# The routed layer's gelu output is stored feature-major inside each token tile

## The chip, the cores and the metric

One core of one Trainium2 chip runs the whole program. The metric is device time in microseconds, the median over runs of the same kernel. The profile is one execution of it; its engines are PE (TensorE matmuls), PEld (TensorE weight loads, which overlap the matmuls), DVE (VectorE), ACT (ScalarE), POOL (GpSimd) and SP (the queue that issues transfers).

## The reference, cut to what matters

Four layers follow one another on x of 64 x 64 x 128 floats: attention, a routed layer, attention, a second feed-forward layer. The change lies in the first routed layer. It regroups 4096 rows of 128 into 512 tokens of 1024 features; all arithmetic is float32 unless a table is split into bfloat16 parts.

```python
def kmoe(x_flat, W_router, A, B, scale, bias, d_in1, d_in2, d_out1, d_out2, top_k):
    logits = x_flat @ W_router.T
    vals, idx = jax.lax.top_k(logits, top_k)
    probs = jax.nn.softmax(vals, axis=-1)
    xs = x_flat.reshape(-1, d_in1, d_in2)
    Ag = A[idx]
    Bg = B[idx]
    Y = jnp.einsum('nkoi,nij,nkpj->nkop', Ag, xs, Bg)
    out = jnp.einsum('nkop,nk->nop', Y, probs).reshape(-1, d_out1 * d_out2)
    return out * scale + bias
x_flat = x.reshape(-1, D1 * D2)
h = kmoe(x_flat, W_up, A_up, B_up, scale_up, bias_up, D1, D2, F1, F2, TOP_K)
h = jax.nn.gelu(h, approximate=False)
y = kmoe(h, W_down, A_down, B_down, scale_down, bias_down, F1, F2, D1, D2, TOP_K)
```

Each token takes 2 of 64 experts. The up call turns 32 x 32 into 64 x 64 (4096 hidden features); the down call routes on those 4096 features and turns them back into 32 x 32.

## The kernel before, in words

The five engines each have a program written out by hand; semaphores tie them together. Sixteen hidden tokens make a "row" of 128 rows of x; a **tile** t (32 of them) holds 16 tokens. In the text below a tile's 512 hidden columns are 8 blocks m (one per token pair) of 64 features c, and the 128 partitions hold two tokens times 64 features of the other axis.

The stages that matter here, in order of time:

- **Up products** (about 169 to 246 us). For each tile PE makes a first product (L1291, from `x_bd`) and the second product of the tile before (L1305, from `t_bd`); DVE multiplies the first by the route's probabilities (L951, two instructions a tile) and then adds the bias to the second and stores it as `h_all` (L959, the **up add**, one instruction a tile, 128 x 512); ACT applies gelu to `h_all` in place (L666).
- **Down router** (246 to 302 us). PE multiplies all of `h_all` with the router table `wd_bd`, accumulating over the 64 features c in one bank: 64 matmuls of 128 x 128 weights with 256 moving columns (L1316, the **router read**). Each is recorded as two **passes** (128 records). `h_all` is the moving operand. Meanwhile ACT, DVE and POOL split the down tables into three bfloat16 parts. Then the scores are transposed and the two best experts picked (L1322 to L1344), and PE gathers the chosen tables (L1370).
- **Down products** (323 to 431 us), in four blocks k of 8 tiles. A block gathers the tables of its tiles; then for each tile PE makes the product **d1** (L1391: 8 matmuls, 16 passes; `h_all` is here the stationary operand, loaded as 64 weight columns for each pass, and `a_bd` moves 128 columns), DVE multiplies it by the probabilities (L1012, two instructions), PE makes the product **d2** (L1411, 32 passes), and DVE transposes it out of the bank (L1022). PE's program order is d1(t+1), d2(t), d1(t+2), d2(t+1): d2(t) waits for DVE's L1012 of tile t, and DVE's L1012 of tile t+1 waits for d1(t+1). In the last block two steps of the next attention layer are interleaved, on PE and on DVE, after the third and the sixth tile.

`banks` is the PSUM tensor of eight banks; `region_h`, `region_a`, `region_t`, `region_x`, `region_r` and `shared` are SBUF; `h_all` is all of `region_h`, `a_bd` and `wd_bd` lie in `region_a`. The trace writes an instruction's operands as out<-in.

The layout of one tile of `h_all` is `t * 512 + m * 64 + c` before. So the router read takes, for one c, every 64th float, and d1 takes a run of 64 floats for one m.

Of the kernel before, what the change touches and what calls it, by code (L numbers as in the profile page):

```python
# [23 lines left out]
ALU = mybir.AluOpType  # L24
# [21 lines left out]
def spread(ap, axis, n):  # L46

    u = ap.unsqueeze(axis)
    shape = list(u.shape)
    shape[axis] = n  # L50
    return u.broadcast_to(shape)


def flamingo_kernel(nc, x_in, ctx_in, consts, gates, rows, cols, attn_w, w_up_router, w_down_router,
                    a_up, b_up, a_down, b_down, bias_up, bias_down, wi_t, wo_t, wg_a, lora_b, out):
    with ExitStack() as ctx:  # L56
        def sb(name, n, dt=F32, p=128):
            return ctx.enter_context(nc.sbuf_tensor(name, [p, n], dt))

        def sem(name):  # L60
            return ctx.enter_context(nc.semaphore(name))

        banks = ctx.enter_context(nc.psum_tensor("banks", [128, 8, 512], F32))
# [9 lines left out]
        gate = sb("gate", 6)  # L73
# [8 lines left out]
        bup = sb("bup", 64)  # L82
# [39 lines left out]
        def ctx_ring(L, k):  # L122
# [30 lines left out]
        h_all = region_h  # L153
# [15 lines left out]
        wd_bd = a_bd = region_a[:, 0:8192]  # L169
# [54 lines left out]
        xbd_ready, s1_pe, tbd_ready, s2_pe, hb_ready, h_ready = (  # L224
            sem("xbd_ready"), sem("s1_pe"), sem("tbd_ready"), sem("s2_pe"), sem("hb_ready"), sem("h_ready"))
# [544 lines left out]
        def _(dve):  # L770
# [151 lines left out]
            for x in range(2):  # L922
                ins = dve.tensor_copy(prb_up[:, x * 128:(x + 1) * 128].rearrange("p (k s i) -> p k s i", k=2, s=2),
                                      spread(prq[:, :, x, :], 3, 32))
# [18 lines left out]
            for j in range(TILES + 1):  # L943
                t = j
                if t < TILES:
                    dve.wait_ge(s1_pe, t + 1)
                    if t >= 2:
                        dve.wait_ge(s2_pe, t - 1)
                    for k in range(2):
                        part = slice(64 * k, 64 * k + 64)  # L950
                        ins = dve.tensor_tensor(  # L951
                            t_bd(t).rearrange("p (m k c) -> p m k c", m=8, k=2)[part, :, k, :],
                            banks[part, t % 3, :].rearrange("p (m c) -> p m c", m=8),
                            spread(prob[part, t * 8:(t + 1) * 8], 2, 64), ALU.mult)
                    ins.then_inc(tbd_ready, 1)
                t = j - 1
                if t >= 0:
                    dve.wait_ge(s2_pe, t + 1)
                    dve.scalar_tensor_tensor(  # L959
                        h_all[:, t * 512:(t + 1) * 512].rearrange("p (m c) -> p m c", c=64),  # L960
                        banks[:, 3 + t % 3, :].rearrange("p (m c) -> p m c", c=64), gate[:, 4:5],
                        spread(bup[:, :], 1, 8), ALU.mult, ALU.add).then_inc(hb_ready, 1)


            for part in range(2):
# [20 lines left out]
            for k in range(4):  # L986
# [17 lines left out]
                for j in range(9):  # L1004
                    t = 8 * k + j
                    if j < 8:
# [3 lines left out]
                        for c in range(2):  # L1010
                            part = slice(64 * c, 64 * c + 64)
                            ins = dve.tensor_tensor(  # L1012
                                u_bd(t).rearrange("p (m c o) -> p m c o", m=16, c=2)[part, :, c, :],
                                banks[part, 4 + t % 2, :].rearrange("p (m o) -> p m o", m=16),
                                spread(prob[part, t * 16:(t + 1) * 16], 2, 32), ALU.mult)
                        ins.then_inc(ubd_ready, 1)
                    t = 8 * k + j - 1
# [106 lines left out]
        def _(pe):  # L1124
# [113 lines left out]
            for q in range(4):  # L1238
                ins = pe.transpose(banks[:, 3, q * 64:(q + 1) * 64], logT_up[:, q * 128:(q + 1) * 128], ident[0:64, 0:64])
# [7 lines left out]
            for k in range(2):  # L1247
                for s in range(2):
                    for x in range(2):
                        c = (s * 2 + x) * 128  # L1250
                        ins = pe.matmul(banks[:, 4 + k, c:c + 128], oh[:, k, x, s, :],
                                        ident_b[:, :], start=True, stop=True)
            ins.then_inc(ru["oh_pe"], 1)
            pe.wait_ge(ru["prb"], 1)
            for x in range(2):
                ins = pe.matmul(banks[:, 6, x * 128:(x + 1) * 128], prb_up[:, x * 128:(x + 1) * 128], ident,
                                start=True, stop=True)
# [8 lines left out]
            for u in range(32):  # L1266
# [3 lines left out]
                for ci in range(4):  # L1270
                    col = 4 * (u % 16) + ci
                    for g in range(4):
# [3 lines left out]
                        ins = pe.matmul(o, up_lo[tb][:, col * 32:(col + 1) * 32], rhs, start=False, stop=True)  # L1276
                ins.then_inc(g_pe, 1)
            for j in range(TILES + 1):
                t = j
# [4 lines left out]
                if t < TILES:  # L1284
# [4 lines left out]
                    for k in range(2):  # L1289
                        for m in range(8):  # L1290
                            ins = pe.matmul(banks[64 * k:64 * k + 64, t % 3, m * 64:(m + 1) * 64],  # L1291
                                            x_bd(t)[:, m * 128 + k * 64:m * 128 + k * 64 + 64],
                                            g_b[:, t * 512 + m * 64:t * 512 + (m + 1) * 64], start=True, stop=True)
                    ins.then_inc(s1_pe, 1)
                t = j - 1
                if t >= 0:
# [6 lines left out]
                    for m in range(8):  # L1303
                        n, x = m // 2, m % 2
                        ins = pe.matmul(banks[64 * x:64 * x + 64, 3 + t % 3, n * 128:(n + 1) * 128],  # L1305
                                        g_a[:, t * 512 + m * 64:t * 512 + (m + 1) * 64],
                                        t_bd(t)[:, m * 128:(m + 1) * 128], start=True, stop=True)
# [3 lines left out]
            pe.wait_ge(h_ready, TILES)  # L1311
            pe.wait_ge(wd_in, 32)
            pe.wait_ge(wd_zero, 8)
            hp = h_all[:, :].rearrange("p (m c) -> p m c", c=64)
            for c in range(64):
                ins = pe.matmul(banks[:, 6, 0:256], wd_bd[:, c * 128:(c + 1) * 128], hp[:, :, c],  # L1316
                                start=(c == 0), stop=(c == 63))
            ins.then_inc(rd["log_pe"], 1)
            pe.wait_ge(rd["log"], 1)
# [1 line left out]
            for k in range(2):  # L1321
                ins = pe.transpose(banks[:, 7, k * 128:(k + 1) * 128], lt2[:, :, k], ident)  # L1322
# [4 lines left out]
            for k in range(2):  # L1327
                for s in range(2):
                    for x in range(2):
                        c = (k * 2 + s) * 128  # L1330
                        ins = pe.matmul(banks[64 * x:64 * x + 64, 0, c:c + 128], oh[:, k, x, s, :], ident_b[:, :],
                                        start=True, stop=True)
# [3 lines left out]
            for m in range(8):  # L1336
                for c in range(2):
                    ins = pe.matmul(banks[64 * c:64 * c + 64, 1, m * 64:(m + 1) * 64], ohq[:, m, :],
                                    par(ident_b[:, :], c), start=True, stop=True)
            ins.then_inc(rd["oh_pe"], 1)  # L1340
            pe.wait_ge(rd["prb"], 1)
            for m in range(8):
                for c in range(2):
                    ins = pe.matmul(banks[64 * c:64 * c + 64, 2, m * 64:(m + 1) * 64],  # L1344
                                    prb_dn[:, m * 64:(m + 1) * 64], par(ident, c), start=True, stop=True)
# [31 lines left out]
            for k in range(4):  # L1377
                gather(k, later)
                pe.wait_ge(da_act, 8 * k + 8)
                pe.wait_ge(da_dve, 8 * k + 8)  # L1380
                for j in range(9):
                    t = 8 * k + j
                    if j < 8:
                        if t >= 2:
                            pe.wait_ge(ubd_ready, t - 1)
                        for n4h in range(2):
                            for k2 in range(2):
                                for c in range(2):
                                    m = (n4h * 2 + c) * 2 + k2
                                    o = (n4h * 2 + k2) * 128  # L1390
                                    ins = pe.matmul(banks[64 * c:64 * c + 64, 4 + t % 2, o:o + 128],  # L1391
                                                    h_all[:, t * 512 + m * 64:t * 512 + (m + 1) * 64],
                                                    a_bd[:, (j * 8 + m) * 128:(j * 8 + m + 1) * 128],
                                                    start=True, stop=True)
                        ins.then_inc(d1_pe, 1)
                    elif k < 3:
                        gather(k + 1, early)
                    t = 8 * k + j - 1
                    if j >= 1:
                        if j == 1:  # L1400
                            pe.wait_ge(db_act, 4 * k + 4)
                            pe.wait_ge(db_dve, 4 * k + 4)
                        pe.wait_ge(ubd_ready, t + 1)
                        if t >= 2:
                            pe.wait_ge(y_rows, t - 1)
                        for n4h in range(2):
                            for q in range(4):
                                for s in range(2):
                                    m = n4h * 4 + q
                                    at = (((j - 1) * 8 + m) * 2 + s) * 32  # L1410
                                    ins = pe.matmul(banks[32 * q:32 * q + 32, 6 + t % 2, n4h * 64:(n4h + 1) * 64],  # L1411
                                                    b_nat[:, at:at + 32],
                                                    u_bd(t)[:, (m * 2 + s) * 64:(m * 2 + s + 1) * 64],
                                                    start=(s == 0), stop=(s == 1))
                        ins.then_inc(d2_pe, 1)
                    if k == 3 and j in ATT1_EARLY:
                        attention_step(1, ATT1_EARLY[j])
# [162 lines left out]
```

## Time and profile before

| | |
|---|---|
| median of 3 runs | 599.29 us (598.25, 599.29, 601.22) |
| span of the profiled execution | 598.5 us |
| PE, share of the span busy | 84% (504.4 us) |
| DVE | 71% (425.1 us) |
| PEld | 67% (398.1 us) |
| ACT | 59% (353.6 us) |
| POOL | 37% (223.8 us) |
| router read L1316 | 55.6 us of PE, 128 passes |
| d1 L1391 | 35.2 us of PE, 512 passes |
| up add L959 | 24.0 us of DVE, 32 instructions |

The span is that of one execution from first to last instruction; it lies inside the three times. Shares of busy time are means over stages with different limits, so a change is judged in its own stage: which engine is busy without a gap there, and which wait ends last.

### The profile page before, as it was taken

What the parts mean: (1) busy time and instruction counts of PE and PEld (TensorE: products, weight loads), DVE (VectorE), ACT (ScalarE), POOL (GpSimd) and SP (SyncE); (2) the same over time, 40 slices, a digit from 0 to 9 for tenths busy, and PEclk for the clock granted to TensorE, in tenths of its full rate; (3) what the DMA queues carried; (4) which work ended last, traced back from release to release, by engine and by line L of the source; (5) the groups of instructions that cost most, each with busy time, mean ns of one, the idle gap of its engine ahead of it and who ended that gap; (6) DMA issues with size and microseconds to landing.
All of it is one profiled execution on the core that took longest, in us unless ns stands there. A gap on an engine that the chain in (4) does not pass through costs nothing. (4 is left out here: it accounts for less than half of the span.)

```text
span 598.5 us, 16110 instructions
## 1 busy us (share of the span) xinstructions
PE 504.4 (84%) x6488; PEld 398.1 (67%) x6488; DVE 425.1 (71%) x1042; ACT 353.6 (59%) x744; POOL 223.8 (37%) x461
## 2 busy tenths in 40 slices
PE   1785878279989999899979898888988857999996
PEld 0564654169889999644468787777766644767764
DVE  4686777838978888680059898889778666867742
ACT  3595775249999999681036344335497745665531
POOL 4377752900022263931000201212347705535433
PEclk9998899679999999899979999899999998999998
DMA  7910000000060060002000000000111000010001
GB/s 214 217 38 18 19 0 2 1 1 4 3 143 3 18 128 3 2 1 70 0 2 2 3 2 2 3 3 2 49 39 37 1 2 1 18 36 19 19 18 36
DMA packets 19946, 17.65 MB, mean 29 GB/s; under 512 B 1472, under 2 KB 18240, under 8 KB 19360
## 3 DMA queue, kind: packets, MB, share of 16 engines
q1 hardware_dynamic: 19872, 16.61, 11.2%
q8 instruction: 52, 0.85, 0.6%
q14 instruction: 22, 0.18, 0.1%
HBM read 14.51 MB, written 2.10 MB: 28 GB/s over the span
## 5 line engine op out<-in xcount | busy, mean ns | idle before, releaser
L546 ACT ACTIVATE region_a<-banks 64x512 f32<-64x512 f32 (+2 forms) x74 | 70.9, 1047 | 103.4 <-PE banks L1370 58.9
L1316 PE MATMUL banks<-region_h,region_a 128*128 128x256 f32 x128 | 55.6, 610 | 1.5 <-ACT region_h L666 1.5
L520 POOL TENSOR_TENSOR region_a<-region_h 128x512 f32<-128x512 f32 x32 | 40.0, 1268 | 43.9 <-DVE region_h L1095 43.7
L529 POOL TENSOR_TENSOR x_res<-x_res,w_att 128x128 f32<-128x128 f32 x32 | 14.6, 455 | 110.1 <-DVE w_att L1022 109.5
L1370 PE MATMUL banks<-shared,region_x 128*128 128x128 bf16 x256 | 45.9, 222 | 6.3 <-DVE region_a L991 4.8
L951 DVE TENSOR_TENSOR region_r<-banks,prob 64x512 f32<-64x512 f32 x64 | 44.1, 689 | 8.3 <-PE banks L1291 7.9
L1012 DVE TENSOR_TENSOR region_t<-banks,prob 64x512 f32<-64x512 f32 x64 | 44.0, 688 | 5.5 <-PE banks L1391 4.3
L1316 PEld LDWEIGHTS banks<-region_h,region_a 128*128 128x128 f32 x128 | 27.1, 212 | 29.4 <-issue 26.7
L1370 PE MATMUL banks<-shared,region_a 128*128 128x128 bf16 x256 | 45.8, 222 | 0.0
L1370 PE MATMUL banks<-shared,region_r 128*128 128x128 bf16 x256 | 45.8, 222 | 0.0
L546 ACT ACTIVATE region_h<-banks 128x512 f32<-128x512 f32 (+2 forms) x40 | 35.6, 960 | 12.1 <-PE banks L1490 9.2
L1305 PE MATMUL banks<-region_r,region_a 128*64 128x128 f32 x512 | 40.4, 276 | 2.4 <-issue 1.7
L546 ACT ACTIVATE region_r<-region_x 32x128 f32<-32x128 f32 x132 | 40.3, 305 | 1.4
L1291 PE MATMUL banks<-region_h,region_r 128*64 128x64 f32 x704 | 40.4, 224 | 0.0
L1291 PEld LDWEIGHTS banks<-region_h,region_r 128*64 128x64 f32 x704 | 39.6, 138 | 0.2 <-issue 0.2
L1095 DVE SCALAR_TENSOR_TENSOR region_h<-banks,region_h 128x512 f32<-128x512 f32 x32 | 22.1, 692 | 21.7 <-PE banks L1461 13.3
L556 ACT ACTIVATE region_a<-x_res,shift,rstd 128x128 f32<-128x128 f32 x64 | 26.1, 482 | 15.8 <-DVEq L302 11.9
L1439 PE MATMUL banks<-region_h,region_a 128*128 128x128 f32 x256 | 33.5, 288 | 2.2 <-POOL region_a L520 2.2
L1391 PE MATMUL banks<-region_a,region_h 128*64 128x128 f32 x512 | 35.2, 284 | 0.0
L1453 PE MATMUL banks<-region_h 128*128 128x512 f32 x64 | 34.1, 615 | 0.7 <-ACT region_h L546 0.7
L1305 PEld LDWEIGHTS banks<-region_r,region_a 128*64 128x64 f32 x512 | 32.5, 137 | 2.9 <-issue 1.8
L1439 PEld LDWEIGHTS banks<-region_h,region_a 128*128 128x128 f32 x256 | 31.6, 200 | 3.4 <-POOL region_a L520 3.0
(217 smaller groups left out, 1341.5 us busy)
## 6 DMA issues: line engine op xcount, KB each, us to landing
x_res<-in_x SPq DMA_DIRECT2D x8, 256.0 KB, 8.6
region_h<-in_ctx SPq DMA_DIRECT2D x8, 256.0 KB, 3.8
region_a<-in_w_down_router SPq DMA_DIRECT2D x2, 1024.0 KB, 11.1
region_t<-in_ctx SPq DMA_DIRECT2D x8, 256.0 KB, 3.0
out_x<-x_res SPq DMA_DIRECT2D x8, 256.0 KB, 2.3
region_h<-in_b_up SPq DMA_DIRECT2D x2, 512.0 KB, 8.1
region_h<-in_a_up SPq DMA_DIRECT2D x2, 512.0 KB, 11.1
region_t<-in_a_down SPq DMA_DIRECT2D x2, 512.0 KB, 6.0
```

The source lines that it names most:

```text
L520: pool.tensor_tensor(h_s(k)[:, part], h1_s[:, part], h2_s[:, part], ALU.add).then_inc(ff["h"], 1)
L546: return act.activation(dst, src, ACT.Copy)
L556: ins = act.activation(dst[:, i * D:(i + 1) * D], x_res[:, k * W + i * D:k * W + (i + 1) * D], ACT.Identity, bias=shift[:, j:j + 1], scale ...
L951: ins = dve.tensor_tensor(t_bd(t).rearrange("p (m k c) -> p m k c", m=8, k=2)[part, :, k, :], banks[part, t % 3, :].rearrange("p (m c) -> ...
L1012: ins = dve.tensor_tensor(u_bd(t).rearrange("p (m c o) -> p m c o", m=16, c=2)[part, :, c, :], banks[part, 4 + t % 2, :].rearrange("p (m o ...
L1291: ins = pe.matmul(banks[64 * k:64 * k + 64, t % 3, m * 64:(m + 1) * 64], x_bd(t)[:, m * 128 + k * 64:m * 128 + k * 64 + 64], g_b[:, t * 51 ...
L1305: ins = pe.matmul(banks[64 * x:64 * x + 64, 3 + t % 3, n * 128:(n + 1) * 128], g_a[:, t * 512 + m * 64:t * 512 + (m + 1) * 64], t_bd(t)[:, ...
L1316: ins = pe.matmul(banks[:, 6, 0:256], wd_bd[:, c * 128:(c + 1) * 128], hp[:, :, c], start=(c == 0), stop=(c == 63))
L1370: ins = pe.matmul(banks[:, v % 4, oi * 128:(oi + 1) * 128], part[i][:, tb, 4 * v + oi, :], ohT, start=(i == 0), stop=(i == 2))
L1391: ins = pe.matmul(banks[64 * c:64 * c + 64, 4 + t % 2, o:o + 128], h_all[:, t * 512 + m * 64:t * 512 + (m + 1) * 64], a_bd[:, (j * 8 + m) ...
L1439: ins = pe.matmul(banks[:, 7, i * D:(i + 1) * D], h_s(k)[:, fc * W + i * D:fc * W + (i + 1) * D], wo_s[:, fc * 128:(fc + 1) * 128], start= ...
L1453: pe.matmul(banks[:, 4 + n % 3, :], wi_s[:, f], f_lnT(k), start=True, stop=False)
```

## The change

Within a tile the column order turns from (m, c) to (c, m): element m of feature c lies at `t * 512 + c * 8 + m`. Three accesses follow:

- The up add still writes 512 floats one after another, but in the order c, m. It now reads the bank with a step of 64 floats (8 of them, then the next c), and each bias value is repeated 8 times in a row where before the 64 values were repeated 8 times.
- The router read takes, for one c, 32 runs of 8 neighbouring floats, one run in each tile, where before it took 256 single floats 64 apart.
- d1 loads its 64 weight columns with a step of 8 floats, where before it loaded 64 neighbours.

Gelu works element by element over whole tiles and does not change. No instruction is added, removed or moved on any engine, and no wait is changed; lines behind L1392 are numbered one higher after the change.

```diff
                     dve.scalar_tensor_tensor(
-                        h_all[:, t * 512:(t + 1) * 512].rearrange("p (m c) -> p m c", c=64),
-                        banks[:, 3 + t % 3, :].rearrange("p (m c) -> p m c", c=64), gate[:, 4:5],
-                        spread(bup[:, :], 1, 8), ALU.mult, ALU.add).then_inc(hb_ready, 1)
+                        h_all[:, t * 512:(t + 1) * 512].rearrange("p (c m) -> p c m", m=8),
+                        banks[:, 3 + t % 3, :].rearrange("p (m c) -> p c m", c=64), gate[:, 4:5],
+                        spread(bup[:, :], 2, 8), ALU.mult, ALU.add).then_inc(hb_ready, 1)
...
-            hp = h_all[:, :].rearrange("p (m c) -> p m c", c=64)
+            hp = h_all[:, :].rearrange("p (t c m) -> p c t m", c=64, m=8)
             for c in range(64):
-                ins = pe.matmul(banks[:, 6, 0:256], wd_bd[:, c * 128:(c + 1) * 128], hp[:, :, c],
+                ins = pe.matmul(banks[:, 6, 0:256], wd_bd[:, c * 128:(c + 1) * 128], hp[:, c],
                                 start=(c == 0), stop=(c == 63))
...
                                     ins = pe.matmul(banks[64 * c:64 * c + 64, 4 + t % 2, o:o + 128],
-                                                    h_all[:, t * 512 + m * 64:t * 512 + (m + 1) * 64],
+                                                    h_all[:, t * 512:(t + 1) * 512].rearrange(
+                                                        "p (c m) -> p m c", m=8)[:, m, :],
                                                     a_bd[:, (j * 8 + m) * 128:(j * 8 + m + 1) * 128],
                                                     start=True, stop=True)
```

## Rows read from the trace of the kernel before

**Rows 1.** Busy time by stretch: start:end and length, engines, clock, DMA share, GB/s.
```profile
169.00:246.30 77.30, 73.17 (x1456) 72.41 (x1454) 65.56 (x93) 70.63 (x204) 30.49 (x65) 1.00 0.23 47
246.30:302.00 55.70, 55.62 (x128) 27.11 (x128) 17.68 (x4) 21.57 (x7) 15.54 (x5) 0.97 0.07 19
326.08:336.37 10.29, 10.14 (x288) 8.31 (x288) 9.76 (x18) 0.00 (x0) 2.29 (x5) 1.00 0.01 3
```

**Rows 2.** Timeline: end of the table splits, and ACT's wait for the router read.
```profile
267.59 3.61 ACT L546 ACTIVATE region_r<-region_t 64x4096 bf16<-64x4096 f32 x1 [0.78 <-DVE region_t L970]
271.32 1.81 POOL L509 MEMSET region_t<- 128x2048 f32 x1 [11.12 <-ACT region_r L546]
...
301.95 0.38 ACT L546 ACTIVATE region_a<-banks 128x256 f32<-128x256 f32 x1 [30.75 <-PE banks L1316]
```

**Rows 3.** Timeline of PE in the last layer: contiguous float32 passes.
```profile
560.74 1.02 PE L1453 MATMUL banks<-region_h 128*128 128x512 f32 x2
561.60 0.38 PE L1454 MATMUL banks<-region_h 96*128 96x512 bf16 x1
...
566.84 3.17 PE L1439 MATMUL banks<-region_h,region_a 128*128 128x128 f32 x26 [0.26 <-POOL region_a L520]
```

**Rows 4.** Busy time in the one stretch of the router read at a low clock.
```profile
248.50:251.90 3.40, 3.40 (x9) 2.46 (x8) 2.12 (x1) 3.38 (x2) 3.34 (x2) 0.51 0.01 2
```

**Rows 5.** Up router (L1148), moving operand at a step of 8 floats: timeline, and its clock.
```profile
122.84 2.08 PE L1148 MATMUL banks<-region_h,shared 128*64 128x64 f32 x16
...
122.80:124.90 2.10, 2.10 (x18) 1.82 (x16) 0.00 (x0) 0.00 (x0) 0.00 (x0) 1.00 0.03 8
```

**Rows 6.** Timeline of the down products: a tile's weight loads, d1, d2, next d1.
```profile
328.35 0.85 PEld L1391 LDWEIGHTS banks<-region_a,region_h 128*64 128x64 f32 x16
328.35 1.09 PE L1391 MATMUL banks<-region_a,region_h 128*64 128x128 f32 x16
...
329.37 0.69 PE L1411 MATMUL banks<-region_t,region_a 128*32 128x64 f32 x32
...
329.99 1.09 PE L1391 MATMUL banks<-region_a,region_h 128*64 128x128 f32 x16
```

**Rows 7.** Timeline of PE: first and last d2 before the next gather, blocks 0 to 3.
```profile
326.08 0.69 PE L1411 MATMUL banks<-region_t,region_a 128*32 128x64 f32 x32 [0.71 <-DVE region_t L1012]
336.37 0.69 PE L1411 MATMUL banks<-region_t,region_a 128*32 128x64 f32 x32
...
354.51 0.29 PE L1411 MATMUL banks<-region_t,region_a 128*32 128x64 f32 x5 [0.88 <-DVE region_t L1012]
364.81 0.31 PE L1411 MATMUL banks<-region_t,region_a 128*32 128x64 f32 x6
...
384.33 0.38 PE L1411 MATMUL banks<-region_t,region_a 128*32 128x64 f32 x11 [1.98 <-DVE region_t L1012]
396.03 0.29 PE L1411 MATMUL banks<-region_t,region_a 128*32 128x64 f32 x4
...
415.56 0.69 PE L1411 MATMUL banks<-region_t,region_a 128*32 128x64 f32 x32 [1.97 <-DVE region_t L1012]
...
429.24 0.69 PE L1411 MATMUL banks<-region_t,region_a 128*32 128x64 f32 x32
```

**Rows 8.** Timeline of the up products: one tile's beat on DVE and PE.
```profile
203.62 1.39 DVE L951 TENSOR_TENSOR region_r<-banks,prob 64x512 f32<-64x512 f32 x2 [0.21 <-PE banks L1291]
205.04 0.75 DVE L959 SCALAR_TENSOR_TENSOR region_h<-banks,gate,bup 128x512 f32<-128x512 f32 x1
```

**Rows 9.** Single DVE lines: count, ns shortest/median/longest, first and last start, shapes.
```profile
L813 DVE STREAM_TRANSPOSE region_x<-region_a x32: 268/270/313, 47.3 to 118.2; 128x128 f32<-128x128 f32 x32
L1022 DVE STREAM_TRANSPOSE w_att<-banks x32: 316/317/318, 327.4 to 431.6; 128x128 f32<-128x128 f32 x32
L837 DVE COPY region_a<-banks x8: 684/692/692, 16.1 to 72.1; 128x512 f32<-128x512 f32 x8
L996 DVE COPY region_a<-banks x16: 1025/1046/1070, 319.7 to 413.1; 128x512 f32<-128x512 f32 x16
```

## The prediction

> **What bounds the kernel now.** I read the busy time by stretch first, then the timeline of the three stages that touch `h_all`. In the up products PE hardly pauses (73.17 of 77.30 us) and DVE has a little room [rows 1]. In the router read PE is busy all the time and nothing else can go on: the splits of the down tables end at 271.2 us (ACT) and 273.1 us (POOL), and then ACT waits 30.75 us, until 301.95, for the scores [rows 1, 2]. So every microsecond taken out of the router read down to about 273 us is taken out of the span. In the down products PE (10.14 of 10.29 us) and DVE (9.76) are both nearly full [rows 1]; a tile takes 1.64 us where PE sets the beat (d1 starts at 328.35 and again at 329.99) and up to 1.77 where DVE does [rows 6], and six tiles from first to last d2 of a block take 10.29, 10.30, 11.70 and 13.68 us [rows 7].
>
> **The router read: what it gains.** A pass now takes 55.62 / 128 = 0.434 us for 256 columns, 1.70 ns a column [rows 1]. Contiguous float32 passes are twice as fast: two passes of 512 columns take 0.86 us (560.74 to the next line at 561.60), so 0.84 ns a column, and 26 passes of 128 columns with 128 weights each follow one another within 3.17 us, about 0.116 us each [rows 3], so the load of 128 weights hides under a pass much shorter than the new one. A low clock does not explain the difference, since the stretch ran at 0.97 [rows 1]. The step does: the up router moves columns 8 floats apart and needs (2.08 - 0.30) / 15 = 0.119 us for 64 columns, 1.86 ns each, at a granted clock of 1.00 [rows 5]. After the change 7 of 8 steps are to the neighbour and one is a jump. Bounds: 0.215 us a pass if the jumps are free, and 32 jumps at 1 ns extra, 0.247, if each costs what the steps of the up router cost. I take 0.217, since 7 of 8 steps are those of the contiguous row.
>
> Not all passes gain. Between 248.5 and 251.9 us the granted clock was 0.51, the lower of the two levels [rows 4]. The change touches little of what comes before it, so I keep it, with 8 passes at 0.434. The new stage: 2.2 us at the high clock (10 passes), 3.4 us at the low one (8), 110 passes at 0.217 = 23.9 us; 29.5 in all, **a gain of 26.1 us** (22.7 with costly jumps). It would end at 275.8 us, behind the splits by 2.7, so nothing else becomes late.
>
> **The up add: what it may cost.** L959 reads its bank with a step of 64 floats. No row shows DVE doing that. The instruction still handles 512 elements and already read and wrote neighbours, so a gain is excluded. The nearest row is the transpose L1022, which reads its bank with a step of 4 floats: 317 ns against 270 for L813, which reads neighbours, so 47 ns for 128 elements and 188 for 512 [rows 9]. The upper bound is the step on SBUF writes: L996 against L837, 1046 - 692 = 354 ns [rows 9]. DVE idles 0.21 us in each tile before L951, and L959 starts right behind it [rows 8], so 188 ns disappear in that idle time and only the last two tiles show them, as ACT's gelus and the router read wait for them: **+0.4 us**. With 354 ns DVE would set the beat: 0.14 us for each of 30 tiles and 0.7 at the end, 5 us.
>
> **d1: what it costs.** Each tile's d1 loads 16 sets of 64 weights, now in 0.85 to 0.88 us, 54.7 ns each, and PE goes straight on to d2 [rows 6]. After the change every weight lies 8 floats from the last. No row shows a weight load with such a step. Bounds: 54.7 ns, if loads do not mind it; 119 ns, if 64 stepped weights take what 64 stepped moving columns take [rows 5]; by the 64-float step of the router read it is 64 x 1.70 = 109 [rows 1]. Plain weights and plain moving columns go at one rate (rows 3: 128 of each fit into one pass of 0.116), so I take the stepped rate for loads too, the middle of 109 and 119: 114 ns. Here 128 moving columns on half of the array need only some 55 ns a pass, as two halves run together, so they cannot hide it: PE's tile grows by a = 16 x (0.114 - 0.0547) = 0.95 us, from 1.64 to 2.59, and PE is the bound instead of DVE in all blocks.
>
> The Trainium skill, page "SBUF — State Buffer", section "Specifications (TRN2)", says that SBUF lines are 16 bytes and that full bandwidth needs two hits on each line, which speaks against this change at d1, where each line would be hit once. The trace agrees for moving columns (1.70 and 1.86 ns against 0.84) [rows 1, 3, 5]; for weights no row here shows it.
>
> By blocks [rows 7]: six tiles take 6 x 2.59 = 15.5 us, against 10.29 and 10.30 in blocks 0 and 1: +5.2 each. Their first d2 also comes later, since two d1 run ahead of it, +1.90, of which the waits for DVE of 0.71 and 0.88 swallow a part: +1.2 and +1.0. Blocks 2 and 3 swallow it whole (1.98 and 1.97). Block 2 gains back what it lost at the low clock behind that wait, since PE no longer idles there: 15.5 - 11.7 = +3.8. In block 3, where attention steps of PE lie between the tiles, six d1 grow by 0.95: +5.7. In all **+22.1 us** (19.9 with 109 ns, 24.6 with 119).
>
> **Sum**, against the profiled span of 598.5 us: -26.1 + 0.4 + 22.1 = -3.6, 594.9. That execution lies 0.8 us below the median of 599.29, and the three runs lie 3 us apart; I forecast 595.
>
> **The rivals.**
> *Weight loads do not mind the step.* Then d1 stays at 1.64 to 1.77 us a tile and the whole router gain is kept: 598.5 - 26.1 + 0.4 = 573. For it: no row shows a stepped load being slow. Against it: loads and moving columns come from the same `region_h`, and at neighbours they have the same rate. The Trainium skill, page "TensorE: Matmul & The Clock Gate", section "LDWEIGHTS (loading the stationary operand)", gives a load as its columns divided by 1.2 GHz whatever their place, 53 ns for 64, which would be this case; the trace agrees for neighbours (54.7) [rows 6].
>
> *DVE pays the full price for the stepped bank read.* With 354 ns or more the up products grow by 5 us: 599.5, and the change comes out even. It decides from 210 ns, the idle time of a tile [rows 8]. For it: DVE's stepped writes do pay [rows 9]. Against: the stepped bank read in L1022 pays little. The Trainium skill, page "PSUM — Partial Sum Buffer", section "Specifications (TRN2)", has 8-byte lines and says that patterns that are not contiguous slow matmuls significantly; it names no DVE read, and L1022's 47 ns are the only row here that touches it.
>
> *Slower: a stepped load no longer hides under the other half's pass.* If load and pass come one after the other, a pass of d1 takes 114 + 55 = 169 ns, a = 1.83 us; six tiles and the late starts give 7.0 us more a block than above: +50 us, 623. It decides early: the router gain is used up at 121 ns a load, and from about 127 the kernel is slower by over 0.5%. Against it: loads of 128 weights hide fully today [rows 3].
>
> *The runs of 8 bring nothing*, since each jump stalls the stream: the gain of 26.1 goes and d1 still pays: 621. Against it: 32 jumps would have to cost 7 ns each.
>
> **How the numbers follow.** Likeliest 0.60, 595: its own range is 590 to 601 (5 us for the two load rates, 3.4 for the jumps, 3 for the scatter of runs). Loads free 0.15 (573), DVE pays 0.13 (599.5), load in the open 0.08 (623), runs useless 0.04 (621). The range 572 to 603 holds the first three but for their edges, about 0.84. Half a per cent, 3 us, is about what this kernel's runs can tell from no change. Faster (below 596.3): 0.37 of the likeliest, all of the free loads, 0.01 of DVE: 0.53. Same: 0.22 and 0.10: 0.32. Slower: the rest, 0.15.
>
> **What would show it.** In the profile after: router passes starting every 0.217 us but for one stretch at the low clock, and ACT's wait for them shrinking from 30.75 to some 4.5 us. L959 between 751 and 960 ns, and DVE still idle before L951. A tile of down products at 2.5 to 2.65 us, d1's 16 loads spread over some 1.8 us, no wait of d2 for L1012 but at block starts, and DVE waiting for d1 in each tile instead. The forecast is wrong if the loads keep 54.7 ns (573), if they exceed 121 (slower), or if L959 takes over 960 ns.

## The result, and the profile after

The changed kernel takes 576.29 us in the median of 4 runs, the kernel before 600.25 (4 runs): a ratio of 0.9603 (95% interval 0.9562 to 0.9645), 4% faster. One of the four runs before, 607.69 us, is 1.6% above the fastest of them; without it their median is 599.29. The profiled execution spans 575.4 us. The forecast was 595 in a range of 572 to 603: the direction is right, the gain is five to six times the one forecast, and the time lies near where the rival with the free weight loads stood (573).

Busy time by stretch (start:end and length, then PE, PEld, DVE, ACT, POOL, then clock, DMA share, GB/s) of the changed kernel: eleven microseconds of the down products, the router read, and the gathers behind it.

```profile
299.00:310.00 11.00, 10.96 (x300) 9.71 (x304) 10.16 (x19) 0.00 (x0) 2.33 (x6) 1.00 0.01 3
248.70:276.60 27.90, 27.88 (x128) 24.22 (x128) 17.68 (x4) 21.51 (x6) 16.75 (x6) 1.00 0.07 20
276.60:296.20 19.60, 15.70 (x280) 14.39 (x280) 16.58 (x34) 13.19 (x16) 0.00 (x0) 1.00 0.11 29
```

The router read lasts 27.9 us in place of 55.6 [rows 1]. Its 128 passes begin 0.217 us apart on average (27.9 less the last pass, over 127). PE sets the down products: 10.96 of 11.00 us.

Single lines of the changed kernel (shortest/median/longest ns, first and last start, shapes):

```profile
L1316 PEld LDWEIGHTS banks<-region_h,region_a x128: 186/190/190, 248.7 to 276.0; 128*128 128x128 f32 x128
L1316 PE MATMUL banks<-region_h,region_a x128: 379/379/483, 248.7 to 276.2; 128*128 128x256 f32 x128
...
L1391 PEld LDWEIGHTS banks<-region_a,region_h x512: 194/212/231, 296.2 to 404.3; 128*64 128x64 f32 x171
L1391 PE MATMUL banks<-region_a,region_h x512: 273/285/488, 296.2 to 404.4; 128*64 128x128 f32 x171
...
L959 DVE SCALAR_TENSOR_TENSOR region_h<-banks,gate,bup x32: 750/751/752, 172.4 to 247.2; 128x512 f32<-128x512 f32 x32
```

The up add keeps its 751 ns to the nanosecond. d1's record of one weight load has grown from 137 to 212 ns, by 75, where the forecast had 59 more for a load (114 less 54.7); but its passes hardly moved. The timeline of the changed kernel in the down products, one tile from d2 to d2, and ACT's wait for the router read:

```profile
276.61 0.38 ACT L546 ACTIVATE region_a<-banks 128x256 f32<-128x256 f32 x1 [3.02 <-PE banks L1316]
...
300.97 1.39 DVE L1012 TENSOR_TENSOR region_t<-banks,prob 64x512 f32<-64x512 f32 x2 [0.30 <-PE banks L1391]
...
302.64 0.69 PE L1412 MATMUL banks<-region_t,region_a 128*32 128x64 f32 x32
...
303.26 1.05 PEld L1391 LDWEIGHTS banks<-region_a,region_h 128*64 128x64 f32 x16
303.26 1.24 PE L1391 MATMUL banks<-region_a,region_h 128*64 128x128 f32 x16
...
304.43 0.69 PE L1412 MATMUL banks<-region_t,region_a 128*32 128x64 f32 x32
```

A tile takes 1.79 us (302.64 to 304.43), against 1.64 before where PE set the beat [rows 6], 1.77 where DVE did, and 2.59 in the forecast. The 16 loads lie in 1.05 us, where 16 times 212 ns would be 3.4, so their records overlap. That alone tells little, since those of neighbours did so before (16 of 137 ns in 0.85 us [rows 6]). The first two loads of a tile tell more. Before, then changed:

```profile
329.99 0.14 PEld L1391 LDWEIGHTS banks<-region_a,region_h 128*64 128x64 f32 x2
...
303.26 0.20 PEld L1391 LDWEIGHTS banks<-region_a,region_h 128*64 128x64 f32 x2
```

Two loads together take hardly longer than one: read singly, the loads of a tile start in pairs 4 to 9 ns apart, before the change and after it. After a tile's first pair, a pair of passes begins every 109 ns before and every 122 now. DVE waits for d1 in each tile, as foreseen, but little: 0.30 us once in the tiles above, and some 0.05 in each of those behind. ACT's wait for the scores has shrunk from 30.75 to 3.02 us [rows 2].

Where the 23.1 us between the two spans lie (start and end of the stages in the two traces):

| | before | changed | difference |
|---|---|---|---|
| start to router read | 246.3 | 248.7 | +2.4 |
| router read | 55.6 | 27.9 | -27.7 |
| picking the experts, first gather | 21.5 | 19.6 | -1.9 |
| down products, blocks 0 to 3 | 108.1 | 110.7 | +2.6 |
| rest | 167.0 | 168.5 | +1.5 |

The first row shows no effect of the change. Six profiled kernels with the same work up to there, but for the order of the up add (before, changed, and e1 to e4 below), begin the router read between 244.5 and 248.7 us, the kernel before at 246.3. The last row lies in the scatter too: e1 to e4 have 166.5 to 170.0 us there. The third row goes with the clock: the stretch behind the router read was granted 1.00 after, where two windows of the kernel before, at 302 to 310.5 and 310.5 to 323.8 us, had 0.77 and 0.89 (0.84 together). With the changed layout that stretch takes 19.6 us at 1.00 (e3, e4), 20.4 to 20.5 at 0.92 (e1, e2) and 21.5 at 0.84 (e9), as before at that clock:

```profile
302.00:310.50 8.50, 5.45 (x88) 4.77 (x88) 6.28 (x23) 2.56 (x4) 0.00 (x0) 0.77 0.01 2
310.50:323.80 13.30, 13.13 (x200) 12.52 (x202) 10.76 (x12) 11.18 (x12) 0.00 (x0) 0.89 0.01 2
```

### The profile page after: what moved, and what is told of

Read it like the earlier page. It is cut to its first block and busy times, and to the rows that moved or that the text cites. A ratio compares the mean times of both kernels' runs of the same rounds, so it can differ in the third digit from the quotient of the medians.

```text
span 575.4 us, 16110 instructions
## 1 busy us (share of the span) xinstructions
PE 481.3 (84%) x6488; PEld 400.0 (70%) x6488; DVE 424.4 (74%) x1042; ACT 353.2 (61%) x744; POOL 223.8 (39%) x461
## 5 line engine op out<-in xcount | busy, mean ns | idle before, releaser
L1370 PE MATMUL banks<-shared,region_x 128*128 128x128 bf16 x256 | 44.7, 219 | 7.0 <-DVE region_a L991 4.8
L951 DVE TENSOR_TENSOR region_r<-banks,prob 64x512 f32<-64x512 f32 x64 | 44.1, 689 | 7.8 <-PE banks L1291 7.3
L1370 PE MATMUL banks<-shared,region_a 128*128 128x128 bf16 x256 | 44.6, 219 | 0.0
L1391 PE MATMUL banks<-region_a,region_h 128*64 128x128 f32 x512 | 39.6, 301 | 0.0
L1095 DVE SCALAR_TENSOR_TENSOR region_h<-banks,region_h 128x512 f32<-128x512 f32 x32 | 22.1, 692 | 21.7 <-PE banks L1462 13.3
L1391 PEld LDWEIGHTS banks<-region_a,region_h 128*64 128x64 f32 x512 | 34.1, 212 | 3.4 <-issue 0.9
L556 ACT ACTIVATE region_a<-x_res,shift,rstd 128x128 f32<-128x128 f32 x64 | 26.1, 483 | 15.8 <-DVEq L302 12.1
L779 DVE BATCH_NORM_STATS2 stat<-x_res 128x6 f32<-128x128 f32 x128 | 27.8, 280 | 9.6 <-DMA x_res<-in_x 8.9
L1440 PEld LDWEIGHTS banks<-region_h,region_a 128*128 128x128 f32 x256 | 31.6, 200 | 3.4 <-POOL region_a L520 3.0
```

The costliest lines, as they stand in the source:

```text
L556: ins = act.activation(dst[:, i * D:(i + 1) * D], x_res[:, k * W + i * D:k * W + (i + 1) * D], ACT.Identity, bias=shift[:, j:j + 1], scale ...
L779: ins = dve.bn_stats(stat[:, at:at + 6], x_res[:, k * W + i * D:k * W + (i + 1) * D])
L951: ins = dve.tensor_tensor(t_bd(t).rearrange("p (m k c) -> p m k c", m=8, k=2)[part, :, k, :], banks[part, t % 3, :].rearrange("p (m c) -> ...
L1370: ins = pe.matmul(banks[:, v % 4, oi * 128:(oi + 1) * 128], part[i][:, tb, 4 * v + oi, :], ohT, start=(i == 0), stop=(i == 2))
L1440: ins = pe.matmul(banks[:, 7, i * D:(i + 1) * D], h_s(k)[:, fc * W + i * D:fc * W + (i + 1) * D], wo_s[:, fc * 128:(fc + 1) * 128], start= ...
```

## The experiments

The term that failed was d1's loads. Two theories can explain loads of 212 ns that follow one another every 65. **SIDE BY SIDE**: a stepped weight costs as much as a stepped moving column, 1.7 to 1.9 ns, but loads for the two halves of the array run at once, and d1's matmuls alternate between the halves. **PORT**: the weight side streams stepped weights at about 1 ns and each load only starts later. For the router read, two theories say how long a run must be: **PAIR** (two floats out of the same 16 bytes suffice) and **JUMP** (each move to another place costs something, and a run of 8 hides it).

The first four runs vary the steps of both reads in the changed kernel; they share a chip.

**e1: d1 loads neighbours again**, all else as changed.

```diff
-  h_all[:, t * 512:(t + 1) * 512].rearrange("p (c m) -> p m c", m=8)[:, m, :],
+  h_all[:, t * 512 + m * 64:t * 512 + (m + 1) * 64],
```

> The changed kernel, but d1 loads 64 neighbouring floats again (it so takes other columns of h_all than the reference wants); the layout, the up add and the router read stay as changed. If the step at d1 costs what the changed trace shows (16 passes in about 1.0 us in place of 0.85), d1's pass goes back from 65 to 55 ns, the down products shrink from 110.7 to some 107 to 108 us, and the time is 2 to 4 us under the changed kernel. Rival: the down products are bound by DVE anyway and the step is fully hidden: no difference.

572.77 us (6 runs), ratio 0.9559 (0.9509 to 0.9609). By time alone that overlaps the changed kernel's interval. By the stage it is plain: from first d1 to last d2 108.2 us (293.4 to 401.5) in place of 110.7, with the load record back at 137:

```profile
L1391 PEld LDWEIGHTS banks<-region_a,region_h x512: 132/137/232, 293.4 to 399.0; 128*64 128x64 f32 x171
```

So the step at d1 costs 2.5 us, not 22. Both executions have a stretch at a low clock in the fourth block (0.75). In the first block, at 1.00 in both, the first d1 and the last d2 begin 17.01 us apart in the changed kernel and 16.38 in e1: 0.63 a block, again 2.5 for four.

**e2, e3, e4: other steps and runs.** d1's step and the router's runs are changed together, as the stages follow one another and each has its own rows. The tile's columns are taken apart as follows (e2; e3 and e4 alike, with the steps that their expectations give):

```diff
-  hp = h_all[:, :].rearrange("p (t c m) -> p c t m", c=64, m=8)       # hp[:, c]
+  hp = h_all[:, :].rearrange("p (t h c m) -> p c t h m", h=2, c=32, m=8)   # hp[:, c % 32, :, :, 0:4]
-  h_all[:, t * 512:(t + 1) * 512].rearrange("p (c m) -> p m c", m=8)[:, m, :],
+  h_all[:, t * 512 + (m // 2) * 128:t * 512 + (m // 2) * 128 + 128].rearrange("p (c w) -> p w c", w=2)[:, m % 2, :],
```

> d1 loads floats 2 apart, and the router read takes runs of 4 floats (both take other columns than the reference wants). Theory PAIR (a float32 stream goes at full rate as long as two of its floats are taken from the same 16 bytes): d1's pass 55 ns, its load record 137 ns, router pass 0.217 us. Rival JUMP (each move to another place costs about 1 ns on top, and a run of 8 hides most of it): router pass about 0.25 us with 64 jumps; d1's load record between 137 and 212 ns.

> d1 loads floats 4 apart, and the router read takes runs of 2 floats (both take other columns than the reference wants). PAIR: the router pass stays at 0.217 us, since each 16 bytes still give two floats; d1 behaves as with step 8, pass 65 ns and load record about 212 ns. JUMP: router pass about 0.33 us (128 jumps); d1's load record between that of step 2 and that of step 8.

> d1 loads floats 64 apart, from eight tiles, and the router read takes single floats 2 apart (both take other columns than the reference wants). PAIR: router pass 0.217 us (two floats of each 16 bytes), d1 as with step 8: pass 65 ns, load record 212. JUMP: router pass towards 0.43 us, since every float is a jump; d1's load slower than with step 8, as the router read at 64 apart was slow.

One run each: 573.72, 574.12 and 579.17 us. Single lines of e2 (runs of 4 at the router, step 2 at d1):

```profile
L1391 PEld LDWEIGHTS banks<-region_a,region_h x512: 135/138/141, 298.8 to 402.9; 128*64 128x64 f32 x171
...
L1316 PE MATMUL banks<-region_h,region_a x128: 379/379/634, 248.7 to 277.9; 128*128 128x256 f32 x128
```

Of e3 (runs of 2, step 4):

```profile
L1391 PEld LDWEIGHTS banks<-region_a,region_h x512: 192/209/231, 292.2 to 399.8; 128*64 128x64 f32 x171
...
L1316 PE MATMUL banks<-region_h,region_a x128: 376/377/484, 244.5 to 272.2; 128*128 128x256 f32 x128
```

Of e4 (single floats 2 apart, step 64 at d1), and its timeline of PE:

```profile
L1391 PEld LDWEIGHTS banks<-region_a,region_h x512: 216/253/264, 294.4 to 406.4; 128*64 128x64 f32 x171
...
L1316 PE MATMUL banks<-region_h,region_a x128: 376/377/483, 246.6 to 274.4; 128*128 128x256 f32 x128
```

```profile
304.05 1.45 PE L1391 MATMUL banks<-region_a,region_h 128*64 128x128 f32 x16
305.42 0.69 PE L1411 MATMUL banks<-region_t,region_a 128*32 128x64 f32 x32
```

The router read is equally fast with runs of 8, 4 and 2 and with single floats 2 apart: at full clock its passes lie 0.216 to 0.218 us from start to start in all of them. In e2 the first eight ran at the low clock and lay 0.427 apart, so that its whole read took 29.6 us:

```profile
248.70:252.20 3.50, 3.46 (x9) 2.74 (x10) 0.00 (x0) 3.50 (x1) 3.44 (x2) 0.54 0.00 0
```

JUMP falls for the router read, where it foresaw 0.25 to 0.43; PAIR holds. The load knows the same edge: full speed with step 2 (138 ns), slow with step 4 (209). One expectation of mine missed: at step 64 a load takes 253 ns and d1's passes lie (1.45 - 0.31) / 15 = 0.076 us apart, not 0.065. So beyond the edge the distance matters a little for loads, as JUMP had it for that one load; why is open.

**e5 and e6: no halves to take turns.** Each d1 matmul loads 128 weights and uses the whole array.

```diff
-  ins = pe.matmul(banks[64 * c:64 * c + 64, 4 + t % 2, o:o + 128],
-                  h_all[:, t * 512:(t + 1) * 512].rearrange("p (c m) -> p m c", m=8)[:, m, :],
+  ins = pe.matmul(banks[:, 4 + t % 2, o:o + 128],
+                  h_all[:, (t // 2) * 1024:(t // 2) * 1024 + 1024].rearrange("p (c m) -> p m c", m=8)[:, m, :],
...
+                  h_all[:, t * 512 + (m // 2) * 128:t * 512 + (m // 2) * 128 + 128],
```

> Each d1 matmul loads 128 weights, 8 floats apart, and writes all 128 partitions, so that the two halves of the array no longer take turns (the product is not the reference's); the router read takes single floats 4 apart. Theory SIDE BY SIDE (a stepped weight costs about 1.8 ns, as a stepped moving column does, and in the changed kernel two loads for two halves of the array ran at once): 128 x 1.8 = 230 ns a pass, d1 about 3.7 us a tile. Rival PORT (the weight side streams stepped weights at about 1 ns each and only starts later, 65 ns for 64): 130 ns a pass, d1 about 2.1 us a tile. Router pass: 0.43 to 0.46 us by either.

> The control of the run before it: d1 with 128 neighbouring weights on all 128 partitions (the product is not the reference's), and the router read takes single floats 8 apart. Both theories: about 110 ns a pass, as in the last layer (0.116), d1 about 1.8 us a tile. Router pass 0.46 us, as the up router's step of 8 floats showed.

One run each, 687.74 and 627.83 us (the last added line of the diff is e6's). Timeline of PE in e5, then its router read as a single line:

```profile
336.74 4.08 PE L1391 MATMUL banks<-region_a,region_h 128*128 128x128 f32 x16
340.75 0.69 PE L1411 MATMUL banks<-region_t,region_a 128*32 128x64 f32 x32
```

```profile
L1316 PE MATMUL banks<-region_h,region_a x128: 607/611/684, 247.5 to 302.8; 128*128 128x256 f32 x128
```

And the same two views of e6:

```profile
337.57 2.05 PE L1391 MATMUL banks<-region_a,region_h 128*128 128x128 f32 x16
339.55 0.69 PE L1411 MATMUL banks<-region_t,region_a 128*32 128x64 f32 x32
```

```profile
L1316 PE MATMUL banks<-region_h,region_a x128: 639/639/724, 248.4 to 307.0; 128*128 128x256 f32 x128
```

A pass with 128 stepped weights takes (4.08 - 0.40) / 15 = 0.245 us, 1.9 ns a weight; with 128 neighbours (2.05 - 0.27) / 15 = 0.119. SIDE BY SIDE said 0.230, PORT 0.130. (These averages hold a tile's first gap, which is longer; the passes behind it lie 0.238 and 0.112 apart.) The router read confirms the edge from the other side: single floats 4 or 8 apart take 55.9 and 59.2 us in all.

**e7 and e8: all loads into one half**, with 32 moving columns, so that the load alone sets the beat.

```diff
-  ins = pe.matmul(banks[64 * c:64 * c + 64, 4 + t % 2, o:o + 128],
+  ins = pe.matmul(banks[0:64, 4 + t % 2, o:o + 32],
...
-  a_bd[:, (j * 8 + m) * 128:(j * 8 + m + 1) * 128],
+  a_bd[:, (j * 8 + m) * 128:(j * 8 + m) * 128 + 32],
```

> d1 loads 64 weights 8 floats apart, but all into the same half of the array, and moves only 32 columns (the other half and three quarters of the columns are left out), so that the pass itself needs some 27 ns and the load sets the beat. SIDE BY SIDE: loads for one half can't run at once, 64 x 1.8 = 115 ns a pass. PORT: 65 ns a pass.

> The control of the run before it: the same with 64 neighbouring weights (the same parts left out). Both theories: the load alone sets the beat, 53 to 60 ns a pass, load record about 137 ns.

One run each, 612.19 and 585.10 us. The first 32 passes of e7 in its timeline, and the busy times and the clock (1.00) of that stretch:

```profile
295.82 4.03 PE L1391 MATMUL banks<-region_a,region_h 128*64 128x32 f32 x32
```

```profile
296.00:300.00 4.00, 4.00 (x47) 3.96 (x49) 2.45 (x4) 0.33 (x1) 0.00 (x0) 1.00 0.01 4
```

And d1 of one tile in e8's timeline, at a clock of 1.00 too (below it):

```profile
305.25 1.12 PE L1391 MATMUL banks<-region_a,region_h 128*64 128x32 f32 x16
```

```profile
303.00:316.00 13.00, 11.34 (x312) 10.26 (x312) 10.47 (x19) 3.71 (x4) 3.19 (x7) 1.00 0.02 4
```

(4.03 - 0.31) / 31 = 0.120 us for 64 stepped weights in one half, 1.88 ns each; (1.12 - 0.22) / 15 = 0.060 for neighbours. PORT foresaw 0.065 for the first. PORT falls: the price of a stepped weight is that of a stepped moving column (1.86 [rows 5]); the changed kernel pays only about half of it a pass, and its loads go to two halves. The pairs tell the same. With one half alone they are gone: the first two loads of a tile, 0.20 us together in the changed kernel, take 0.32 in e7, and each later load starts 120 ns behind the last. Later tiles of e7 ran at a clock of 0.50, and 16 passes still took 2.13 us, 0.121 each, so these loads do not depend on the clock. The two loads, a later tile, and its clock:

```profile
306.58 0.32 PEld L1391 LDWEIGHTS banks<-region_a,region_h 128*64 128x64 f32 x2 [0.17 <-issue]
...
306.58 2.13 PE L1391 MATMUL banks<-region_a,region_h 128*64 128x32 f32 x16
...
303.00:316.00 13.00, 13.00 (x216) 11.90 (x209) 7.39 (x14) 0.00 (x0) 1.82 (x4) 0.50 0.01 3
```

**e9: the same idea at the up router.** ACT copies the normalised rows out of the bank in the order in which L1148 reads them.

```diff
-  copy(lnT_all[:, k * W:(k + 1) * W], banks[:, 0, :]).then_inc(m_lnT, 1)
+  copy(lnT_all[:, k * W:(k + 1) * W].rearrange("p (r n) -> p r n", r=8),
+       banks[:, 0, :].rearrange("p (n r) -> p r n", r=8)).then_inc(m_lnT, 1)
...
-  tok = lnT_all.rearrange("p (n r) -> p n r", r=8)                     # tok[:, n, r]
+  tok = lnT_all.rearrange("p (k r n) -> p r k n", r=8, n=64)           # tok[:, r, k0:k1]
```

> The changed kernel, with the same idea carried to the up router: ACT copies each normalised chunk out of its bank in the order feature, token, reading the bank with a step of 8 floats, so that L1148 moves runs of 64 neighbours. SIDE BY SIDE and PORT agree on the router: its 64-column passes fall from 119 to 55 ns, its 256-column passes from 461 to 217. The last two groups (64 columns each, 2.1 us) lie on the path, so some 2 us less; the earlier ones lie beside attention work. ACT's copy should keep its 0.59 us if a stepped bank read is as free for ACT as L959 showed it to be for DVE; if ACT pays for it, the copy takes 1.0 us, eight times, and the gain may be lost.

573.19 us (6 runs), ratio 0.9533 (0.9481 to 0.9585). Timeline of PE (256, 128 and twice 64 moving columns, 16 passes each):

```profile
88.96 3.67 PE L1149 MATMUL banks<-region_h,shared 128*64 128x256 f32 x16
...
98.66 1.96 PE L1149 MATMUL banks<-region_h,shared 128*64 128x128 f32 x16
...
116.80 1.97 PE L1149 MATMUL banks<-region_h,shared 128*64 128x64 f32 x16
...
119.47 1.15 PE L1149 MATMUL banks<-region_h,shared 128*64 128x64 f32 x16
```

And the clock of the two groups with 64 columns:

```profile
116.80:118.80 2.00, 2.00 (x19) 1.88 (x19) 0.00 (x0) 1.70 (x1) 0.37 (x2) 0.52 0.00 0
119.50:120.60 1.10, 1.10 (x17) 0.98 (x16) 0.00 (x0) 0.00 (x0) 0.00 (x0) 1.00 0.06 15
```

The last group takes 1.15 us in place of 2.08 [rows 5], and ACT's copies into `region_h` keep their 0.57 to 0.60 us. The passes halve as foreseen where the clock is 1.00. The first group with 64 columns ran at 0.52 and took 1.97 us, where the kernel before took 2.13 at 0.50: at the low clock the new order gained next to nothing. So about one of the expected 2 us on the path shows in these rows. The interval still overlaps that of the changed kernel, so the gain of some 3 us is likely, not shown by time.

**e10: the table evictions turned round**, on DVE and ACT alike.

```diff
-  dst = (g_b if u < 16 else g_a)[:, :].rearrange("p (m c) -> p c m", c=64)
-  dve.tensor_copy(dst[:, 4 * (u % 16):4 * (u % 16) + 4, :], banks[...].rearrange("p b (c m) -> p (b c) m", c=2)
+  dst = (g_b if u < 16 else g_a)[:, :].rearrange("p (m c) -> p m c", c=64)
+  dve.tensor_copy(dst[:, :, 4 * (u % 16):4 * (u % 16) + 4], banks[...].rearrange("p b (c m) -> p m (b c)", c=2)
...
-  dst = b_nat.rearrange("p (m s o) -> p o s m", m=64, s=2)
-  src = banks[:, v % 4, :].rearrange("p (o s m) -> p o s m", o=4, s=2)
+  dst = b_nat.rearrange("p (m s o) -> p m s o", m=64, s=2)
+  src = banks[:, v % 4, :].rearrange("p (o s m) -> p m s o", o=4, s=2)
```

> The changed kernel, with the table evictions (L937, L991, L996 on DVE and their partners on ACT) turned round: they read the bank with a step and write runs of 4 floats, where they read neighbours and wrote single floats far apart. If a stepped bank read is free, as L959 showed, and 4 neighbouring floats are enough for a write, L996 falls from 1046 to some 690 ns, L991 from 1027 to 690, L937 from 1972 to 1220, and the gathers, in which PE waits for DVE's and ACT's evictions, get shorter by up to 0.3 us a step: 10 to 25 us less in all. Rival: the write's cost is not in the single floats but in jumping at all, and nothing changes.

561.63 us (6 runs), ratio 0.9366 (0.9324 to 0.9408), well clear of the changed kernel's interval. Groups of lines (busy us, mean ns | idle before, and what ended it):

```profile
L991 DVE COPY region_a<-banks 64x512 f32<-64x512 f32 x32 | 20.1, 695 | 1.3 <-PE banks L1370 1.2
L996 DVE COPY region_a<-banks 128x512 f32<-128x512 f32 x16 | 11.1, 692 | 5.1 <-PE banks L1370 4.5
L937 DVE COPY region_h<-banks 128x1024 f32<-128x1024 f32 x8 | 9.8, 1226 | 6.2 <-PE banks L1276 6.2
...
L546 ACT ACTIVATE region_a<-banks 64x512 f32<-64x512 f32 x33 | 19.5, 590 | 61.6 <-PE banks L1370 56.1 <-PE banks L1148 3.5
```

L996 falls from 1046 ns [rows 9] to 692, which is what a copy of neighbours takes, and ACT's 64 x 512 copies from 1049 to 590. Runs of 4 floats write at full speed, and a bank read with a step of 64 to 256 floats costs neither DVE nor ACT anything. The down products with their gathers shrink from 110.7 to 101.2 us (291.3 to 392.5), and the gather of the up tables from 30.6 (137.0 to 167.6) to 28.4 (133.5 to 161.9). That is some 12 of the 14.7 us between the two medians; where the others lie was not traced.

**e11: a layout that serves both reads.** By PAIR, two floats side by side are enough for the router read, and a step of 2 is free for d1. So the tile is laid out as (q, c, w) with m = 2q + w. The up add has three free dimensions then and becomes a plain add; its factor (the layer's scale) is multiplied into the probabilities, once.

```diff
-  dve.scalar_tensor_tensor(h_all[...].rearrange("p (c m) -> p c m", m=8),
-      banks[:, 3 + t % 3, :].rearrange("p (m c) -> p c m", c=64), gate[:, 4:5], spread(bup[:, :], 2, 8), ALU.mult, ALU.add)
+  dve.tensor_tensor(h_all[...].rearrange("p (q c w) -> p q c w", q=4, w=2),
+      banks[:, 3 + t % 3, :].rearrange("p (q w c) -> p q c w", q=4, w=2), spread(spread(bup[:, :], 2, 2), 1, 4), ALU.add)
...
+  link(dve.tensor_scalar(pr[:, :], pr[:, :], gate[:, 4:5], None, ALU.mult))
...
-  hp = h_all[:, :].rearrange("p (t c m) -> p c t m", c=64, m=8)
+  hp = h_all[:, :].rearrange("p (q c w) -> p c q w", c=64, w=2)
```

> The changed kernel with the tile laid out in pairs (q, c, w with m = 2q + w) in place of feature-major: the router read takes runs of 2 floats and d1 loads floats 2 apart. The up add becomes a plain add (three free dimensions), the layer's scale goes into the probabilities once. PAIR: both reads go at full rate, router pass 0.217 us, d1's pass 55 ns with a load record of 137 ns, the down products about 107 to 108 us in place of 110.7; so 2 to 4 us under the changed kernel, ratio to the kernel before about 0.955. JUMP: the router read is slower by 10 us and nothing is won.

573.33 us (6 runs), ratio 0.9561 (0.9517 to 0.9606). Single lines of it:

```profile
L1317 PE MATMUL banks<-region_h,region_a x128: 376/377/483, 248.2 to 275.8; 128*128 128x256 f32 x128
...
L1392 PEld LDWEIGHTS banks<-region_a,region_h x512: 135/138/141, 297.0 to 401.2; 128*64 128x64 f32 x171
```

Both reads are at full speed, and from first d1 to last d2 pass 106.8 us (297.0 to 403.8). The gain of 3 us over the changed kernel lies inside the intervals, as with e1.

**e12: e9, e10 and e11 together.**

> The pair layout, the turned evictions and the contiguous up router together. If the three work in different stages, their gains add: 576.3 less 14.7 (evictions), 3 (up router) and 2.6 (pairs), about 556, ratio to the kernel before about 0.926. If two of them share a wait, for example the turned evictions make the down products wait for something else, the sum is not reached: 559 to 561.

557.15 us (6 runs), ratio 0.9286 (0.9250 to 0.9322): close to the sum of the three (556), and the fastest version. Its interval just clears that of e10. From first d1 to last d2 it takes 98.4 us (286.7 to 385.1), with a span of 554.0 and this use of the engines:

```profile
PE 463.7 (84%) x6488; PEld 392.2 (71%) x6488; DVE 398.8 (72%) x1043; ACT 323.0 (58%) x744; POOL 224.3 (40%) x461
```

## Why the prediction was right or wrong, point by point

- **Router read: right.** A pass of 0.217 us was forecast from the contiguous rows, 0.216 was measured, and the upper bound with costly jumps is refuted (e2 to e4). The stage gained 27.7 us in place of 26.1, since the low clock at its start [rows 4] was not there in this execution. In e2 it was, and the stage took 29.6 us where 29.5 had been forecast.
- **Up add: forecast at 188 ns more, it was 0.** The 47 ns between the two transposes [rows 9] were taken for the price of the step; L959 pays none with its step of 64, and what the 47 ns are stays open. The stall on DVE before L951 stayed at 0.21 us. The rival in which DVE pays 354 ns is out.
- **d1: here the prediction failed.** Its step was "so I take the stepped rate for loads too, the middle of 109 and 119: 114 ns", multiplied by 16 as if the loads followed one another. The rate itself was right, even low (0.120 us for 64 weights in one half, e7). The error is the multiplication: loads for the two halves run side by side, so 16 of them take about as long as 8, and PE's tile grew by 0.15 us, not 0.95. A pair of passes took 109 ns before, about what its 128 moving columns need (107 at 0.84 ns [rows 3]), and takes 122 now, about one stepped load (120, e7). Where DVE had set the beat at 1.77 us a tile, PE's 1.79 adds next to nothing. The term of 22.1 us measured 2.5 (e1).
- The text had the clue and used it for the matmuls only: it says that 128 moving columns need only some 55 ns "as two halves run together". What holds for the passes holds for their loads. Averages could not show it: loads of neighbours lie 54.7 ns apart in the two-half d1 and, in e8, 60 ns apart in a single half. But the trace of the kernel before did: its 54.7 ns are no time of a load, since two loads start almost together (two in 0.14 us) and the next two start about 103 ns behind them, close to the 107 of the moving columns.
- The rival that came nearest, weight loads that do not mind the step, gave nearly the right time (573) for a wrong reason: a stepped load does cost double (e5, e7); most of it was hidden, not free. The Trainium skill, page "TensorE: Matmul & The Clock Gate", section "LDWEIGHTS (loading the stationary operand)", gives a load as its columns divided by 1.2 GHz; an estimate from it is 107 ns for 128 weights, and e5's stepped passes took 245. The Trainium skill, page "SBUF — State Buffer", section "Specifications (TRN2)", has lines of 16 bytes and wants two hits on each. This agrees with e2 to e6 for both operands: the edge lies between a step of 2 floats and one of 4.
- **What carried through**: DVE waits for d1 in each tile (some 0.05 us), blocks 2 and 3 hide the late start, the table splits still end before the router read does, and ACT's wait shrank to 3.0 us (4.5 forecast, with the low clock; 4.7 in e2, which had it).

## What to carry to other kernels

Count a stepped read by the number of floats taken from 16 bytes rather than by the distance: two were enough for TensorE on either side, one alone doubled the time at full clock (for loads only steps of 2, 4, 8 and 64 were run); and let a step lie in the bank read of DVE or ACT, where it was free here, rather than in the write to SBUF. Before a slower weight load is multiplied by its count, see whether consecutive loads go to different parts of the array: those overlap. And one cheap layout (pairs) can serve two readers that want different orders.

## What the runs showed of the hardware that was not expected

- Stepped weight loads for two halves of the array overlap: 65 ns a pass where one half alone takes 120. The 5 ns over half of 120 are the first gap of a tile: its second pair begins 222 ns behind the first, later pairs 122 apart.
- What a step costs does not grow at the low clock: 16 passes with 64 moving columns 8 floats apart take 2.08 us at 1.00 [rows 5] and 2.13 at 0.50 in the kernel before, with neighbours 1.15 at 1.00 and 1.97 at 0.52 (e9). So the gain of the order is a gain at full clock.
- A load at a step of 64 floats is slower than at 4 or 8 (0.076 against 0.065 us a pass), while the router's moving read at 64 floats was not slower than at 8 (0.434 [rows 1] against 0.46, e6).
- DVE's and ACT's reads of a bank with a step cost nothing (751 ns before and after; 692 in L996 after turning), while writes of single floats far apart to SBUF cost 354 ns more for 512 [rows 9], and runs of 4 floats nothing.
